# Ternary FFN on 8 cores: high parts of h rounded by transfers, the second row tile stored in halves, new orders of ScalarE, VectorE and TensorE

### What is the reference?

```python
w = weights[subjects]; b = bias[subjects]
y = einsum('bct,bcd->bdt', x, w) + b[:, :, None]      # 64x64 per batch entry

def ternary(w, group=64):
    wb = w.astype(bfloat16); wg = wb.reshape(-1, group)
    scale = clip(mean(abs(wg), -1, keepdims=True), 1e-08, None)
    return (clip(round(wg / scale), -1, 1) * scale).reshape(w.shape)

h = square(relu(einsum('bsd,hd->bsh', y, ternary(W_fc))))      # 512 -> 2048
hn = h * rsqrt(mean(square(h), -1, keepdims=True) + eps)
out = x + einsum('bsh,dh->bsd', hn, ternary(W_proj))           # 2048 -> 512
```

### Which lines change?

The high parts of h of quads 1 to 3 are no longer computed by ScalarE (1 and 3) and VectorE (2): GpSimd's queue copies h to h_hi, an fp32 to fp32r transfer of 512 KB, once h of the quad is there, and `low` waits for its landing. The transfers share the queue with the accumulations, in the order round 1, round 2, add 1, round 3, add 2. The second row tile is scaled and stored in two halves of its columns. The orders of calls on ScalarE, VectorE and TensorE are changed, from the front on.

```diff
--- before.py
+++ after.py
@@ -62,7 +62,8 @@
 DIRECT = {0: 1, 4: 2, 5: 2, 6: 2, 8: 2, 9: 3, 10: 1, 11: 2, 12: 2}
 FC_CHUNKS = 9
 
-HIGH_BY_VECTOR = (2,)
+
+HIGH_BY_TRANSFER = (1, 2, 3)
 
 
 def width(c):
@@ -88,6 +89,7 @@
     N_SUBJ = 8
     assert MT == 2 and T == 512 and B == 4
 
+    OUTPUTS = [(0, slice(0, T)), (1, slice(0, T // 2)), (1, slice(T // 2, T))]
     S_BATCH, S_SIDE, S_COND = MT, MT + B, MT + B + C
     x_tiles = x.rearrange("(m p) t -> p m t", p=P)
 
@@ -190,7 +192,7 @@
         relu_done = sem("relu_done")
         h_ready = sem("h_ready")
         h_hi_ready = sem("h_hi_ready")
-        h_hi_copied = sem("h_hi_copied")
+        h_rounded = [sem(f"h_rounded{q}") for q in range(NQ)]
         h_lo_ready = sem("h_lo_ready")
         acc_full = sem("acc_full")
         gram_mm = sem("gram_mm")
@@ -231,7 +233,7 @@
 
         def highs_by_scalar(q):
 
-            return len([p for p in range(q + 1) if p not in HIGH_BY_VECTOR])
+            return len([p for p in range(q + 1) if p not in HIGH_BY_TRANSFER])
 
         def wait_final(eng, c):
             if not all_direct(c):
@@ -266,10 +268,10 @@
             sp.dma_start(small_sb[:, :], small).then_inc(small_in, 16)
             for m in range(MT):
                 sp.dma_start(x_sb[:, m, :], x_tiles[:, m, :]).then_inc(x_in[m], 16)
-            for m in range(MT):
-                sp.wait_ge(rows_ready, m + 1)
-                sp.dma_start(out[m * P:(m + 1) * P, :], x_sb[:, m, :]).then_inc(stored, 16)
-            sp.wait_ge(stored, 16 * MT)
+            for k, (m, cols) in enumerate(OUTPUTS):
+                sp.wait_ge(rows_ready, k + 1)
+                sp.dma_start(out[m * P:(m + 1) * P, cols], x_sb[:, m, cols]).then_inc(stored, 16)
+            sp.wait_ge(stored, 16 * len(OUTPUTS))
 
         @block.gpsimd
         def _(pool):
@@ -284,11 +286,22 @@
                 load(c)
             nc.gpsimd.memset(minus_half[:, :], -0.5).then_inc(pool_consts, 1)
             nc.gpsimd.memset(ones_sq[:, :], 1.0).then_inc(pool_consts, 1)
-            pool.wait_ge(fourth_ready, 2)
-            pool.dma_start(h[:, 0, :, :], h[:, 1, :, :], accum_op=ALU.add).then_inc(added, 16)
-            pool.wait_ge(fourth_ready, 3)
-            pool.wait_ge(added, 16)
-            pool.dma_start(h[:, 0, :, :], h[:, 2, :, :], accum_op=ALU.add).then_inc(added, 16)
+
+            def round_high(q):
+                pool.wait_ge(h_ready, q + 1)
+                pool.dma_start(h_hi[:, q, :, :], h[:, q, :, :]).then_inc(h_rounded[q], 16)
+
+            def add_fourths(q, n):
+                pool.wait_ge(fourth_ready, q + 1)
+                if q > 1:
+                    pool.wait_ge(added, 16 * (q - 1))
+                pool.dma_start(h[:, 0, 0:n, :], h[:, q, 0:n, :], accum_op=ALU.add).then_inc(added, 16)
+
+            round_high(1)
+            round_high(2)
+            add_fourths(1, 4)
+            round_high(3)
+            add_fourths(2, 4)
             pool.wait_ge(pool_consts, 4)
             pool.wait_ge(ms_step, 3)
             nc.gpsimd.tensor_tensor(rinv[:, :], ms_eps[:, :], minus_half[:, :], ALU.pow).then_inc(rinv_ready, 1)
@@ -363,42 +376,40 @@
                     rows = slice(b * C, (b + 1) * C)
                     nc.scalar.copy(cond_w[rows, m, b * C:(b + 1) * C],
                                    cond_sel[rows, m, :]).then_inc(cond_ready, 1)
+            y_high(0)
             digit(0)
             digit(1)
-            y_high(0)
             y_high(1)
             y_low(0)
             y_low(1)
+            widen(1)
             digit(2)
-            widen(1)
             digit(3)
             widen(2)
             digit(4)
             widen(3)
             digit(5)
             relu(0)
+            high(0)
+            digit(6)
+            digit(7)
             square(0)
-            digit(6)
-            high(0)
-            digit(7)
-            digit(8)
             relu(1)
             widen(7)
             square(1)
-            high(1)
-            digit(9)
+            digit(8)
             fourth(0)
             relu(2)
+            digit(9)
+            square(2)
             widen(9)
-            square(2)
+            relu(3)
             digit(10)
-            relu(3)
+            square(3)
             fourth(1)
-            square(3)
             widen(10)
             digit(11)
             fourth(2)
-            high(3)
             widen(11)
             digit(12)
             widen(12)
@@ -450,14 +461,10 @@
                     nc.vector.tensor_tensor(fold_sb[:, 0, :], fold_sb[:, 0, :], fold_sb[:, 1, :], ALU.add
                                             ).then_inc(folded, 1)
 
-            def high(q):
-                dve.wait_ge(h_ready, q + 1)
-                nc.vector.tensor_copy(h_hi[:, q, :, :], h[:, q, :, :]).then_inc(h_hi_copied, 1)
-
             def low(q):
                 dve.wait_ge(h_ready, q + 1)
-                if q in HIGH_BY_VECTOR:
-                    dve.wait_ge(h_hi_copied, HIGH_BY_VECTOR.index(q) + 1)
+                if q in HIGH_BY_TRANSFER:
+                    dve.wait_ge(h_rounded[q], 16)
                 else:
                     dve.wait_ge(h_hi_ready, highs_by_scalar(q))
                 nc.vector.tensor_tensor(h_lo[:, q, :, :], h[:, q, :, :], h_hi[:, q, :, :].bitcast(F32),
@@ -510,9 +517,9 @@
             difference(1)
             absolute(2)
             scale_direct(0)
-            scale(1)
             level(2)
             absolute(3)
+            scale(1)
             difference(2)
             level(3)
             absolute(4)
@@ -525,35 +532,34 @@
             level(5)
             absolute(6)
             difference(5)
+            absolute(7)
+            level(6)
             scale_direct(4)
-            level(6)
-            absolute(7)
+            level(7)
             difference(6)
             absolute(8)
-            level(7)
+            difference(7)
             scale_direct(5)
-            difference(7)
-            level(8)
-            difference(8)
             absolute(9)
             scale(7)
+            level(8)
             scale_direct(6)
+            difference(8)
+            low(0)
             level(9)
             absolute(10)
             difference(9)
-            low(0)
             scale_direct(8)
             level(10)
+            absolute(11)
             scale(9)
-            absolute(11)
             difference(10)
             scale_direct(9)
             low(1)
+            scale(10)
             level(11)
+            difference(11)
             absolute(12)
-            scale(10)
-            difference(11)
-            high(2)
             low(2)
             scale_direct(10)
             level(12)
@@ -580,10 +586,11 @@
             dve.wait_ge(rinv_ready, 1)
             for m in range(MT):
                 dve.wait_ge(x_in[m], 16)
-            for m in range(MT):
+            for m, cols in OUTPUTS:
                 dve.wait_ge(acc_full, m + 1)
-                nc.vector.scalar_tensor_tensor(out=x_sb[:, m, :], in0=acc_ps[:, m, :], scalar=rinv[:, m:m + 1],
-                                               in1=x_sb[:, m, :], op0=ALU.mult, op1=ALU.add).then_inc(rows_ready, 1)
+                nc.vector.scalar_tensor_tensor(out=x_sb[:, m, cols], in0=acc_ps[:, m, cols], scalar=rinv[:, m:m + 1],
+                                               in1=x_sb[:, m, cols], op0=ALU.mult, op1=ALU.add
+                                               ).then_inc(rows_ready, 1)
 
         @block.tensor
         def _(pe):
@@ -711,7 +718,7 @@
             idle(1)
             y_remainder(0)
             y_remainder(1)
-            idle(2)
+            idle(1)
             means(3)
             first_product(0, 0)
             means(4)
@@ -719,10 +726,10 @@
             idle(1)
             means(5)
             first_product(2, 0)
+            means(6)
             first_product(2, 1)
-            means(6)
+            means(7)
             first_product(3, 0)
-            means(7)
             first_product(3, 1)
             means(8)
             first_product(4, 0)
@@ -732,26 +739,26 @@
             first_product(5, 1)
             first_product(6, 0)
             first_product(6, 1)
+            first_product(7, 0)
             means(10)
-            first_product(7, 0)
             first_product(7, 1)
             first_product(8, 0)
+            first_product(8, 1)
             means(11)
-            first_product(8, 1)
             projection(9, 0)
             projection(9, 1)
             projection(9, 2)
+            squares(3, 0, first=True)
             projection(9, 3)
+            squares(3, 2)
+            squares(3, 3)
+            projection(10, 0)
             means(12)
-            squares(3, 0, first=True)
-            squares(3, 1)
-            projection(10, 0)
             projection(10, 1)
             projection(10, 2)
-            squares(3, 3)
-            squares(3, 2)
             projection(10, 3)
             projection(11, 0)
+            squares(3, 1)
```

### What did one profiled run look like?

How to read it: one execution, slowest core, us unless ns; L and a number is a source line. 1 busy time by engine, 2 the same in 40 slices (tenths; PEclk the granted TensorE clock), 3 DMA queues, 4 the chain that set the end, 5 groups by cost and what they waited for, 6 DMA issues and landing times.

```text
span 58.2 us, 879 instructions; the slowest of 8 cores (57.4 to 58.2 us)
## 1 busy us (share of the span) xinstructions
PE 51.5 (88%) x303; PEld 39.2 (67%) x306; DVE 48.7 (84%) x86; ACT 42.0 (72%) x51; POOL 10.4 (18%) x24
## 2 busy tenths in 40 slices
PE   1999978994999999999999979999999999999700
PEld 0333656362977989997988959685878788588400
DVE  4379865685999999999999999999999998991730
ACT  4718422875899999999999999999999993500000
POOL 2999992000000000000000000006001400004000
PEclk9999999999999999999999999999999999999995
DMA  0799999999999999999995000000790295000054
GB/s 0 184 248 145 139 152 152 128 175 156 158 180 152 166 173 166 177 177 169 172 186 107 3 11 0 0 0 6 152 208 0 45 208 107 0 0 0 0 204 156
DMA packets 2884, 6.64 MB, mean 114 GB/s; under 512 B 320, under 2 KB 576, under 8 KB 2880
## 3 DMA queue, kind: packets, MB, share of 16 engines
q0 software_dynamic: 2160, 5.24, 56.6%
q1 hardware_dynamic: 720, 1.35, 8.4%
HBM read 9.21 MB, written 0.52 MB: 167 GB/s over the span
## 4 chain that ended last, share of the span: by engine, by line
ACT 40%; DMA 25%; issue 14%; PE 8%; DVE 4%; POOL 4%; POOLq 0%; ACTq 0%
DMA w_raw<-w_all 17%; ACT w_tern L302 16%; DMA h<-h 8%; ACT z_relu L316 6%; PE acc_ps L663 6%; ACT h L323 5%; ACT wt L309 5%; ACT h L340 4%; POOL w_raw L277 3%; ACT h_hi L344 3%; DVE x_sb L585 1%; PE gram_ps L632 1%; DVE fold_sb L446 1%; DVE w_diff L425 1%; DVE fold_sb L450 1%
## 5 line engine op out<-in xcount | busy, mean ns | idle before, releaser
L302 ACT ACTIVATE w_tern<-w_diff 128x1024 int16<-128x1024 bf16 (+2 forms) x13 | 16.1, 1248 | 3.5 <-DVE w_diff L425 3.5
L612 PE MATMUL z_ps<-y_hi,wt 128*128 128x256 f32 x64 | 16.8, 299 | 0.1
L612 PE MATMUL z_ps<-y_lo,wt 128*128 128x256 f32 x64 | 15.6, 282 | 0.0
L612 PEld LDWEIGHTS z_ps<-y_hi,wt 128*128 128x128 f32 x64 | 12.2, 190 | 1.1 <-ACT wt L309 0.7
L612 PEld LDWEIGHTS z_ps<-y_lo,wt 128*128 128x128 f32 x64 | 12.2, 191 | 0.1
L425 DVE TENSOR_TENSOR w_diff<-w_raw,w_level 128x1024 int16<-128x1024 int16 (+2 forms) x13 | 10.5, 809 | 0.1
L596 PE MATMUL mean_ps<-w_abs,block_mean 128*128 128x256 bf16 (+2 forms) x50 | 8.7, 296 | 2.0 <-DVE w_abs L412 1.8
L439 DVE TENSOR_TENSOR wt<-w_tern,w_level 128x1024 fp32r<-128x1024 int16 (+2 forms) x9 | 10.4, 1160 | 0.0
L649 PE MATMUL acc_ps<-wt,h_hi 128*128 128x512 f32 x24 | 9.7, 405 | 0.0
L649 PE MATMUL acc_ps<-wt,h_lo 128*128 128x512 f32 x24 | 9.4, 392 | 0.0
L309 ACT CAST wt<-w_tern 128x1024 fp32r<-128x1024 bf16 (+2 forms) x8 | 7.9, 984 | 0.9 <-DVE w_tern L432 0.9
(11 more groups left out here) (60 smaller groups left out, 56.5 us busy)
## 6 DMA issues: line engine op xcount, KB each, us to landing
w_raw<-w_all POOLq DMA_DIRECT2D x4, 512.0 KB, 21.7
w_raw<-w_all POOLq DMA_DIRECT2D x7, 256.0 KB, 11.7
h<-h POOLq DMA_DIRECT2D x2, 512.0 KB, 4.5
x_sb<-x SPq DMA_DIRECT2D x2, 256.0 KB, 5.4
out<-x_sb SPq DMA_DIRECT2D x2, 256.0 KB, 2.1
small_sb<-small SPq DMA_DIRECT2D x1, 291.0 KB, 3.0
w_raw<-w_all POOLq DMA_DIRECT2D x2, 128.0 KB, 6.6
```

The lines of the kernel that those rows point to most:

```text
L302: nc.scalar.activation(part(w_tern, c).bitcast(I16), part(w_diff, c).bitcast(BF16), ACT.Tanh, scale=DIGIT_SCALE).then_inc(digit_ready, 1)
L612: mm = nc.tensor.matmul(z_ps[:, q % 2, j * ROWS:(j + 1) * ROWS], fc_stationary(q, j, t), y[:, t, :], start=(t == 0 and y is y_hi), stop=(t ...
```

### What were the times without the change?

| | |
|---|---|
| time, median of 3 (lowest to highest) | 60.48 us (59.9 to 61.19) |
| the profiled execution's own time, its span | 60.01 us, 58.2 us |
| spans of the 8 cores, granted clock | 57.4 to 58.2 us, 0.989 to 1.000 |
| busy: TensorE, VectorE, ScalarE, GpSimd | 51.5, 48.7, 42.0, 10.4 us |
| chain that ended last, share of the span | ScalarE 40%, DMA 25%, issue 14%, TensorE 8%, VectorE 4%, GpSimd 4% |
| TensorE's wait for the fold of the fourth powers | 0.5 us |

### What happened to the run time?

Slower: a run takes 2.2% more time than it did.

The changed kernel took 61.28 us (median of 4, 61.0 to 62.49), the kernel before 60.19 us beside it on the same chip: ratio 1.022, 95% interval 1.017 to 1.027. It is slower, by 1.1 us by the medians and 1.3 us by the ratio. Single executions of any kernel, the kernel before too, come out up to 2 us longer when one core lags, and the ratios leave those out while the medians don't, so the ratio is the one to go by where the two differ.

A forecast was written before the change was run, and what follows sets the result against it. TensorE, nearly back to back from about 14 to 55 us, was taken to bound, with VectorE and ScalarE also full from 35 to 40 us. Middle -0.5 and tail -0.1 us: 60.48 - 0.6 = 59.9 us, range 59.0 to 60.9.

The forecast's parts named there:

- the second accumulation lands as before: GpSimd's second accumulating transfer, whose fold already holds TensorE for 0.54 us: expected to land near 49 us, as before.
- The danger: Second accumulation lands 1.5 us later behind quad 3's rounding, TensorE stands before the fourths: 61.7 us; slower by over 2%: 0.09.
- priced at no more than 4.5 us each: Three added 512 KB rounding transfers: each at most the 4.5 us of an accumulating transfer of the same size.
- The middle: Projections: with ScalarE spared high(1), widen(10) ends about 0.5 us earlier, later digits and scale follow: -0.5 us.
- The estimate of about 2 us of gaps: TensorE from about 14 to 55 us: only about 2 us of gaps in 40, through which spared time can return.
- The tail: Last evacuation halved: first half of the store starts 0.3 us earlier, last half lands only a little sooner: -0.1 us.

### Why was the prediction wrong, and which of its steps held?

**The main cause.** The change was forecast to gain 0.6 us and cost 1.1 us (61.28 us against 60.19). The cost is the start of a serial chain. For the norm, two accumulating transfers of about 4.6 us each add up the fourth powers of quads 0 to 2, the second waiting for the first; then VectorE folds the sum, and TensorE's four matmuls of the folded sum (`fourths`) stand in its order ahead of the last projection. ScalarE's new order puts the square of quad 3 ahead of the fourth powers of quad 1, the input of the first transfer. Counted from the first matmul of the first product, on core 1, the fourth powers start 0.57 us later, and VectorE's new order puts a 0.69 us absolute value in the middle of GpSimd's issue of that transfer (the time that its instruction keeps GpSimd), which takes 1.37 us instead of 0.89. The fold comes 1.10 us later, and TensorE, arriving at the same moment as before, waits 1.7 us instead of 0.65. With ScalarE's two calls swapped back, and the first squares on TensorE moved one projection later so that it doesn't stand for them, the changed kernel took 60.08 us against 59.86 us for the kernel before on that chip (ratio 1.004, 1.000 to 1.007). With the same swap put into the kernel before, alone, that became slower by 3.3% (2.5 to 4.0%); the first accumulation is issued 1.09 us later there, and a cast of VectorE in the middle of it makes its issue 1.28 us long. With the second accumulation left out of the changed kernel, and quad 2 with it out of the sum of squares, TensorE did not wait and the time was 59.62 us.

**The step that failed: the second accumulation lands as before.** The prediction expected that landing near 49 us, as before, and gave no term for the new orders. It followed ScalarE's casts and digits, and says nothing of the fourth powers of quad 1, which the diff moves behind the square of quad 3. It saw that the fold already held TensorE for 0.54 us, so that every delay of this chain would be paid in full, but did not follow the chain back to its first input. Before, the second accumulation waited for ScalarE's fourth powers of quad 2 (issued at 44.47 us). The first, issued at 39.30 us, landed 4.6 us later, at 43.9 us, and with 0.5 us from a landing to the next issue it would have allowed 44.4 us: 0.1 us of slack. In the changed kernel the second accumulation landed 36.03 us after the first product instead of 34.92.

**The danger was named, its cause was not.** The prediction's way to a slower kernel was that the second accumulation would land 1.5 us later, queued behind the rounding of quad 3. A delay came, of 1.1 us, but not from there: with the rounding of quad 3 back on ScalarE the kernel still took 61.31 us, and with all three transfers added to the old orders 59.98 us against 59.86. The transfers share the queue and cost the chain no time that can be told. They were priced at no more than 4.5 us each and took 5.0, 5.1 and 5.9 us to land on core 1 of the changed kernel; that did no harm, as no computation of h_lo waited for one, on any core. The chance given to a slower kernel, 0.09, was small for a chain that was already known to bound.

**The middle: -0.5 us expected, 0.0 measured.** This step said that ScalarE, spared two passes, would hand its scaled weights to TensorE about 0.5 us earlier, and that TensorE would gain as much. The first half held: counted from the first product on core 1, ScalarE's last three widening casts start 0.43, 0.50 and 0.28 us earlier. The second half failed: TensorE issues its last projection matmul ahead of the fourths 35.54 us after the first product, against 35.53. The removed work was real (two ScalarE passes of 1.04 us, one VectorE pass of 0.69 us), but with the transfers put into the kernel before, alone, TensorE arrived only 0.1 us earlier. The step took its price from the cast of chunk 10, which ends just before its projection, and not from what TensorE stood there: 0.15 us. Two waits of TensorE's weight loads in the kernel before, then four in the changed kernel, core 1, from the timeline (in brackets the time that they stood, and for what):

```profile
36.70 0.19 PEld L649 LDWEIGHTS acc_ps<-wt,h_hi 128*128 128x128 f32 x1 [0.31 <-DVE wt L439]
41.47 0.19 PEld L649 LDWEIGHTS acc_ps<-wt,h_hi 128*128 128x128 f32 x1 [0.15 <-issue]
```
```profile
36.36 0.19 PEld L656 LDWEIGHTS acc_ps<-wt,h_hi 128*128 128x128 f32 x1 [0.56 <-DVE wt L450]
38.29 0.52 PEld L629 LDWEIGHTS gram_ps<-h 128*128 128x128 f32 x4 [0.25 <-ACT h L336]
41.70 0.55 PEld L603 LDWEIGHTS mean_ps<-w_abs,block_mean 128*128 128x128 bf16 x4 [0.28 <-issue]
45.26 0.19 PEld L656 LDWEIGHTS acc_ps<-wt,h_hi 128*128 128x128 f32 x1 [0.18 <-issue]
```

The 0.15 us ahead of chunk 10 is gone, but the wait for VectorE's scaled weights ahead of the first projection grew from 0.31 to 0.56 us, and in the new order the squares of quad 3 wait 0.25 us for ScalarE. ScalarE's spared time turned in part into waits for VectorE; this one, ahead of the cast of chunk 11 in the changed kernel, was not there before:

```profile
44.10 1.05 ACT L322 CAST wt<-w_tern 128x1024 fp32r<-128x1024 bf16 x1 [0.79 <-DVE w_tern L443]
```

The estimate of about 2 us of gaps fits the trace: from the first product to the fourths' own wait, TensorE's weight loads stood 2.0 us in the kernel before. But only 0.4 us of that was for ScalarE, near 18 us, so it was no measure of what sparing ScalarE could give back.

**The tail: -0.1 us expected, nothing measured.** This step is the second row tile scaled and stored in halves. The half stores land in 1.9 us instead of 2.1, but there are two of them, and VectorE's evacuation is in three instructions. From TensorE's last matmul to the end of the span, the middle of the 8 cores is 3.3 us before and 3.3 us after. Pricing the split near zero was right; no run took it away alone.

**The long issue.** GpSimd's issue of the accumulation took 0.87 to 0.90 us in the rows shown here, and 1.28 to 1.38 us in those in which VectorE ran a `tensor_scalar` or a cast on SBUF in the middle of it; `tensor_tensor` of 1.22 us across it left it at 0.90. Moving the one absolute value ahead brought the issue of the changed kernel from 1.37 to 0.90 us and the fourths 0.45 us forward. The Trainium skill, "SBUF — State Buffer", section "Who interferes with whom", states that copies, casts and `tensor_scalar` can take the port pair that VectorE shares with GpSimd, and that `tensor_tensor` has no such mode and contends with GpSimd's reads alone. The Trainium skill, "SBUF — State Buffer", section "SBUF: two separate sides", says that GpSimd cannot write the descriptors of its transfers while VectorE holds that pair. The traces agree on which instructions lengthen the issue, 1.28 us and more against 0.90; that the ports and the descriptors are the reason, no run here shows.

**What stays open.** The two shares, 0.55 us for the order on ScalarE and 0.5 us for the issue, are read from the traces. The run that took the second away alone, with VectorE's absolute value moved ahead, showed it in its trace (0.46 us) but not in its time, which scattered too much. Of the 2.0 us that the swap alone cost the kernel before, the trace accounts for 1.5. The new front orders were not undone alone; with the chain mended, what is left of all other changes is 0.4% (0.0 to 0.7%).

### What carries over to other kernels?

Where a long serial chain of transfers ends in a wait of the bounding engine, trace it back to its first input and keep that input first in the order of the engine that makes it: work moved ahead of it costs its length less the chain's slack (here 1.05 us and 0.1 us), though no engine is busier. Price what sparing an engine gives back by the waits of the bounding engine that name it as the releaser, not by how late the spared engine delivers. When transfers are issued from GpSimd's queue, look at which VectorE instruction runs during a critical issue, and keep casts and `tensor_scalar` on SBUF out of those moments.

### What did the runs show of the hardware?

With nothing in the way, GpSimd's issue of an accumulating transfer of 512 KB took 0.9 us and that of a rounding one 0.54 us; of the rounding of quad 3, issued right behind an accumulation, it took 0.56 to 1.37 us. The accumulating transfer moved 197 to 201 GB/s while it had the engines; with the rounding transfer of the same size behind it, the stretch in which the rounding ran moved 397 GB/s. Changed kernel, core 1, in stretches of 1 us from 42 us (busy time of each engine, clock, DMA share, GB/s):

```profile
42.00:43.00 1.00, 1.00 (x6) 0.69 (x5) 0.74 (x2) 1.00 (x2) 0.00 (x0) 1.00 1.06 197
43.00:44.00 1.00, 1.00 (x6) 0.79 (x5) 1.00 (x3) 0.31 (x1) 0.00 (x0) 1.00 1.03 197
44.00:45.00 1.00, 1.00 (x6) 0.82 (x5) 1.00 (x2) 0.90 (x1) 0.00 (x0) 1.00 1.10 397
```

From the landing of one accumulation to the issue of the next, GpSimd took 0.5 us in each of the four kernels in which the landing released it. And when, with the fourth powers of quad 1 put first again, the issue of a rounding transfer and an absolute value of VectorE overlapped by their ends only, each took hardly longer (0.56 and 0.74 us instead of 0.54 and 0.69).
